# Moving the preparation of the indices into round 0, and the node chain from round 0 to rounds 1, 2, 4, 5 and 6

## The edit

The preparation of pair k+1 is done inside pair k of round 0, on PE and DVE between the edge work. Round 0 has no node chain any more: its gathered source rows are stored in a new DRAM table `x_src`, and the chain takes them from there in round 1. So the chain lies in rounds 1, 2, 4, 5 and 6 instead of 0, 1, 2, 4, 5 and the first two pairs of 6, and two further steps after the edge pairs of round 6 let its last pairs run out. The slot columns are computed beside the last pair of round 0, the other columns after it. The `radial` blocks are dealt to rounds 0 to 5 (5, 4, 4, 5, 4, 3) instead of 0 to 6 (4, 4, 4, 4, 3, 3, 3).

```diff
         table = [dram(f"table{r}", (E + 1 if r < 3 else 2 * E, D)) for r in range(8)]
         edge_w = dram("edge_w", (E, D))
+        x_src = dram("x_src", (E, D))
         root_dram = dram("root_dram", (3, E), BF16)
...
-        CHAIN_AT = {r: PAIRS * (n + 1) - 1 for r, n in enumerate((0, 1, 2, 2, 3, 4, 5))}
+        CHAIN_AT = {r: PAIRS * n - 1 for r, n in enumerate((0, 1, 2, 2, 3, 4))}
         FREED = {0: 0, 3: 1, 7: 2, 8: 3}
-        CHAIN = {0: 0, 1: 1, 2: 2, 4: 3, 5: 4, 6: 5}
+        CHAIN = {1: 0, 2: 1, 4: 2, 5: 3, 6: 4}
         ALONE = (3, 7)
-        PEELED = {0: 3, 1: 3, 6: 3}
+        PEELED = {1: 3, 2: 3}
+        DRAIN = 2
...
-                self.beside = r not in ALONE and not (r == 6 and not self.third)
+                self.beside = r not in ALONE
+                self.edges = not isinstance(k, int) or k < PAIRS
...
+        AFTER = {0: range(0, 5), 1: range(5, 9), 2: range(9, 13), 3: range(13, 18), 4: range(18, 22),
+                 5: range(22, 25)}
+        assert AFTER[5].stop == PAIRS
         SPAN = WIDE // C
...
                         body(r, k, Parts(r, k, peeled + i))
+                if r == 6:
+                    for k in range(PAIRS, PAIRS + DRAIN):
+                        body(r, k, Parts(r, k))
                 if finish:
                     finish(r)
+
+        def round_0(eng, body0):
+
+            body0(0)
+            with eng.Fori(1, PAIRS - 1) as k:
+                body0(k)
+            body0(PAIRS - 1)
 
         block = ctx.enter_context(nc.Block())
...
+            def keep_source(k, b):
+                wait_dma(sp, got_src[b], k + 1, 16 * J)
+                transfer(sp, edge_rows(x_src, 2 * k + b), g_src[b][:, :, :], put_xs[b])
+
+            def keep_edges(k, b):
+                wait(sp, "e_rdy", 2 * k + b, sep=True)
+                transfer(sp, edge_rows(table[0], 2 * k + b), e_out[b][:, :, :], put_e[b])
+
+            def stores_0(k):
+                more = not isinstance(k, int) or k + 2 < PAIRS
+                keep_source(k, 0)
+                if not isinstance(k, int) or k:
+                    keep_edges(k - 1, 1)
+                if more:
+                    prep_load(k + 2, 0)
+                keep_source(k, 1)
+                if more:
+                    prep_load(k + 2, 1)
+                keep_edges(k, 0)
+            stores_0(0)
+            with sp.Fori(1, PAIRS - 2) as k:
+                stores_0(k)
+            stores_0(PAIRS - 2)
+            stores_0(PAIRS - 1)
+            keep_edges(PAIRS - 1, 1)
 
...
-                    if part.first == NODE:
+                    if part.first:
 
                         wait(sp, "x_T", 2 * part.K + b - 2, sep=True)
-                        transfer(sp, x_in[b][:, :, :], node_rows(a["x"], 2 * (part.K - PAIRS) + b), got_x[b])
-                    if r in selfs:
+                        rows_of = edge_rows(x_src, 2 * part.K + b) if part.first == SRC else \
+                            node_rows(a["x"], 2 * (part.K - PAIRS) + b)
+                        transfer(sp, x_in[b][:, :, :], rows_of, got_x[b])
+                    if r in selfs and part.edges:
                         if r == 3:
                             if not isinstance(k, int) or k:
                                 wait(sp, "e_var", 2 * PAIRS + g - 2, sep=True)
...
@@ -538,6 +582,9 @@
                     if k + 1 < PAIRS:
                         loads(r, k + 1, Parts(r, k + 1))
                     stores(r, k, Parts(r, k))
+                if r == 6:
+                    for k in range(PAIRS, PAIRS + DRAIN):
+                        stores(r, k, Parts(r, k))
 
...
@@ -607,7 +654,8 @@
                 for b in range(2):
                     g = 2 * k + b
                     if r == 0:
-                        wait(pool, "x_T", G + b - 2)
+                        wait(pool, "s_T", G + b - 2)
+                        wait_dma(pool, put_xs[b], k, LOAD)
                         gather(g_src_all[b], a["x"], column(index, g), got_src[b])
                         wait(pool, "e_T", G + b - 2)
                         gather(g_dst_all[b], a["x"], column("dst", g), got_dst[b])
...
-            def find(k):
+            def find(k, b):
+                g = 2 * k + b
+                bank = ps[find_bank[b]]
+                pe.wait_ge(s["p_mask"], 3 * g + 3)
+                pe.wait_ge(s["p_count"], g + 1)
+                if not isinstance(k, int) or k:
+                    pe.wait_ge(s["p_found"], g - 1)
+                fr = bank[0:P, 0:FOUND].rearrange("p (j c) -> p j c", j=J)
+                for j in range(J):
+                    for h in range(2):
+                        mm(fr[:, j, :], step_u[h][b][:, j * P:(j + 1) * P], diff[:, h, :],
+                           start=(h == 0), stop=(h == 1))
+                for j in range(J):
...
+            def body0(k):
+
                 for b in range(2):
                     g = 2 * k + b
-                    pe.wait_ge(s["p_mask"], 3 * g + 3)
-                    pe.wait_ge(s["p_count"], g + 1)
-                    if not isinstance(k, int):
-                        pe.wait_ge(s["p_found"], g - 1)
-                    fr = ps[find_bank[b]][0:P, 0:J * (P + 1)].rearrange("p (j c) -> p j c", j=J)
-                    for j in range(J):
-                        for h in range(2):
-                            mm(fr[:, j, :], step_u[h][b][:, j * P:(j + 1) * P], diff[:, h, :],
-                               start=(h == 0), stop=(h == 1))
-                    for j in range(J):
-                        i = mm(ps[count_bank[b]][0:P, j:j + 1], cnt_row[b][:, j * P:(j + 1) * P], ident[:, 0:1],
-                               start=True, stop=True)
-                    i.then_inc(s["p_find"], 1)
-            find(0)
...
-                for i in (1, 2):
-                    find(step * 2 + i)
-            pe.wait_ge(s["p_found"], 2 * PAIRS)
+                    wait(pe, "e_mean", g - 2)
+                    wait_dma(pe, got_src[b], k + 1, 16 * J)
+                    to_cols(src_bank[b], lambda j: g_src[b][:, j, :]).then_inc(s["s_T"], 1)
+                    wait(pe, "e_ps_free", g - 2)
+                    wait_dma(pe, got_dst[b], k + 1, 16 * J)
+                    to_cols(dst_bank[b], lambda j: g_dst[b][:, j, :]).then_inc(s["e_T"], 1)
+                    wait(pe, "e_dT_sb", g)
+                    by_rows(dst_bank[b], xdT[b], w_sage_self[:, :], bias=0)
+                    wait(pe, "scan", g)
+                    by_rows(src_bank[b], run[b], w_sage_neigh[:, :]).then_inc(s["e_rows"], 1)
+                    if not isinstance(k, int) or k + 1 < PAIRS:
+                        find(k + 1, b)
+
+            for b in range(2):
+                find(0, b)
+            round_0(pe, body0)
...
-                    edge_in(B)
-                    sage(B)
-                    local_rows(A, 2)
-                    local_rows(B, 1)
-                    gcn2(B)
-                    edge_out(B)
-                    local_rows(B, 2)
-                else:
-                    sage(B)
-                    edge_in(B)
-                    local_rows(A, 2)
-                    local_rows(B, 1)
-                    edge_out(B)
-                    gcn2(B)
-                    local_rows(B, 2)
+                edge_in(B)
+                sage(B)
+                local_rows(A, 2)
+                local_rows(B, 1)
...
@@ -930,6 +976,7 @@
                         mm(ps["h2"][:, 0:C], mw1[:, :], hid1[(i - 1) % 2], start=True, stop=True
                            ).then_inc(s["m2_ps"], 1)
 
+            radial(0)
...
+            def body0(k):
+
+                def dst_cols(b):
+                    g = 2 * k + b
+                    wait(act, "e_T", g)
+                    wait(act, "e_rows", g - 2)
+                    f(xdT[b][:, :], ps[dst_bank[b]][:, 0:C], ACT.Copy).then_inc(s["e_dT_sb"], 1)
+
+                def mean(b):
+                    g = 2 * k + b
+                    wait(act, "e_rows", g)
+                    wait(act, "cnt_col", k)
+                    wait(act, "e_ps_free", g - 2, sep=True)
+                    by_col(e1[b], rows(src_bank[b]), "rcnt", g).then_inc(s["e_mean"], 1)
+
+                wait(act, "cnt_col", k)
+                f(col["sq1"][:, bass.ds(2 * J * k, 2 * J)], col["cnt"][:, bass.ds(2 * J * k, 2 * J)], ACT.Sqrt
+                  ).then_inc(s["cnt_root"], 1)
+                dst_cols(0)
+                if not isinstance(k, int) or k:
+                    edge_2(0, k - 1, 1)
+                mean(0)
+                edge_2(0, k, 0)
+                dst_cols(1)
+                mean(1)
+
+            round_0(act, body0)
+            edge_2(0, PAIRS - 1, 1)
+            act.wait_ge(s["cols"], 2)
+            f(col["root"][:, :], col["deg"][:, :], ACT.Sqrt).then_inc(s["setup_act"], 1)
+            f(col["tmpa"][:, :], col["dstf"][:, :], ACT.Sqrt).then_inc(s["setup_act"], 1)
+            radial(0)
             act.wait_ge(s["cols"], 3)
             rounds(act, body, finish)
 
...
```

(133 more changed lines are left out.)

184 lines of the change are left out of this document (53 added, 131 removed).

## What the kernel has to compute

```python
x = _layernorm(x + sage(x, W, b, src, dst))          # mean of x[src] over each run of equal dst
x = _layernorm(x + lightgcn(edge_index, x))          # three sparse propagations
x = _layernorm(x + gcn3(x, W1, b1, W2, b2, W3, b3))  # x@W, propagate, relu; three times; one more propagate
x = _layernorm(x + tensor_messages(x, edge_attr_3, edge_weight, src, dst, ...))
# every propagation: jax.ops.segment_sum(h[src] * norm[:, None], dst), with self loops in gcn3
```

## The kernel as it stood

| | before |
|---|---|
| time, median of 3 | 4018.62 us (3996.04 to 4037.83) |
| the profiled execution, its span | 4023.67 us, 4021.9 us |
| busy share of the span | PE 71%, DVE 75%, ACT 53%, POOL 56% |
| granted clock of TensorE, mean | 0.827 |

### Profiler output for the unedited kernel

How to read it: one execution, slowest core, us unless ns; L and a number is a source line. 1 busy time by engine, 2 the same in 40 slices (tenths; PEclk the granted TensorE clock), 3 DMA queues, 4 the chain that set the end, 5 groups by cost and what they waited for, 6 DMA issues and landing times.

```text
span 4021.9 us, 77728 instructions
## 1 busy us (share of the span) xinstructions
PE 2857.1 (71%) x16252; PEld 2232.7 (56%) x16252; DVE 3008.2 (75%) x10081; ACT 2121.9 (53%) x5521; POOL 2234.9 (56%) x2217
## 2 busy tenths in 40 slices
PE   4997787788888888332499989999766532366665
PEld 4996666666665666222277666676555322244443
DVE  6888888858996897677678886888433588676666
ACT  0005777769997998221278776777422455411111
POOL 2006777746663665555345534555377566477776
PEclk9758999989998999555599998999777555577777
DMA  4334766668776877899755554555455466433332
GB/s 89 91 84 120 196 186 188 190 163 165 154 155 120 158 152 151 161 177 170 161 157 162 166 149 139 167 162 167 116 155 153 131 155 156 122 100 98 97 99 78
DMA packets 786722, 579.25 MB, mean 144 GB/s; under 512 B 88045, under 2 KB 701261, under 8 KB 786556
## 3 DMA queue, kind: packets, MB, share of 16 engines
q1 hardware_dynamic: 716236, 435.85, 38.8%
q0 software_dynamic: 70400, 142.50, 20.7%
HBM read 336.17 MB, written 243.66 MB: 144 GB/s over the span
## 4 chain that ended last, share of the span: by engine, by line
DVE 28%; POOL 21%; issue 19%; PE 13%; ACT 8%; DMA 5%; SPq 3%; DVEq 2%; ACTq 1%; POOLq 0%
POOL g_src L594 12%; POOL g_dst L594 5%; POOL out_dram L648 4%; DVE run L1506 4%; DVE u_st L1455 3%; DVE v_sb L1550 3%; DMA loc<-table 3%; DVE v_sb L1547 3%; SPq L301 2%; ACT e_out L998 2%; DVE z_st L1455 2%; PE ps_h L704 2%; ACT x_out L998 2%; DVE u_mv L1458 2%; PE ps_e L704 2%
## 5 line engine op out<-in xcount | busy, mean ns | idle before, releaser
L594 POOL DMA_INDIRECT g_src<-table,index_slot_or_local x1000 | 982.4, 982 | 803.7 <-PE ps_e L670 411.2
L594 POOL DMA_INDIRECT g_src<-table,index_slot_or_zero x600 | 629.8, 1050 | 495.4 <-issue 165.3
L1506 DVE TENSOR_TENSOR_SCAN run<-mask,run,ps_e 128x500 f32<-128x500 f32 (+1 forms) x225 | 281.9, 1253 | 324.9 <-PE ps_e L670 295.7
L998 ACT ACTIVATE x_out<-v_sb,u_nb,u_rs 125x128 f32<-125x128 f32 x1000 | 412.3, 498 | 0.0
L594 POOL DMA_INDIRECT g_src<-in_x_dram,index_src x200 | 214.3, 1072 | 352.0 <-PE ps_xT L670 264.0
L675 PE MATMUL ps_r<-ident,run 128*125 128x128 f32 x400 | 94.8, 375 | 357.5 <-DVE run L1506 357.3
L810 PE MATMUL ps_h<-x2T,w_gcn 128*128 128x500 f32 x500 | 261.3, 604 | 72.8 <-ACT x2T L998 56.4
L675 PEld LDWEIGHTS ps_r<-ident,run 128*125 128x125 f32 x400 | 71.5, 252 | 414.9 <-DVE run L1506 414.0
L681 PEld LDWEIGHTS ps_h<-w_gcn,h2T 128*125 128x125 f32 x2000 | 257.6, 192 | 68.1 <-issue 64.4
L681 PEld LDWEIGHTS ps_z<-w_sage_self,xT 128*125 128x125 f32 x2000 | 248.6, 188 | 50.4 <-issue 34.1
L670 PE MATMUL ps_e<-ident,g_src 125*128 125x125 f32 x1100 | 197.9, 310 | 109.0 <-DMA g_src<-table,index_slot_or_local 89.4
(11 more groups left out here) (285 smaller groups left out, 7674.8 us busy)
## 6 DMA issues: line engine op xcount, KB each, us to landing
table<-e_out SPq DMA_DIRECT2D x400, 224.0 KB
g_dst<-table SPq DMA_DIRECT2D x300, 224.0 KB
x_in<-in_x_dram SPq DMA_DIRECT2D x200, 224.0 KB
out_dram<-x_out SPq DMA_DIRECT2D x200, 224.0 KB
table<-loc SPq DMA_DIRECT2D x150, 224.0 KB
loc<-table SPq DMA_DIRECT2D x150, 224.0 KB
g_src<-table,index_slot_or_local POOLq DMA_INDIRECT x1000
work<-in_dst_ext_dram SPq DMA_DIRECT2D x50, 250.5 KB
```

The costliest lines, as they stand in the source:

```text
L594: pool.indirect_dma_start(out=dst[:, j, :], out_offset=None, in_=src, in_offset=bass.IndirectOffsetOnAxis(ap=index[:, j:j + 1], axis=0)).t ...
L998: return nc.scalar.activation(out_, in_, func, bias=bias, scale=scale)
L1506: v.tensor_tensor_scan(run[b][:, :], mask[:, bass.ds(g * C, C)], xT[b][:, :] if r == 0 else ps[e_bank(r, b)][:, 0:C], run[1 - b][:, C - 1: ...
```

## Measured

Run time went up by 1.1%.

| | before | after |
|---|---|---|
| time, median of 9 each | 4019.14 us (3996.04 to 4037.83) | 4052.10 us (4041.05 to 4063.93) |
| the profiled execution, its span | 4021.9 us | 4050.3 us |

The ratio is 1.011, with a 95% interval of 1.0085 to 1.0135: the change makes the kernel slower by about 1%; whether by more than 1% the interval leaves open. The prediction was 4085 us with a range of 3960 to 4170.

The account below looks back on a forecast made before the run. Preparation bound by TensorE, round 0 by GpSimd, then hand-overs; round 1 by transfers with contention. 4018 - 185 + 120 + 5 + 120 + 15 - 8 = 4085 us, range 3960 to 4170.

Parts of the forecast that it names:

- gain spent twice: Whole kernel: the preparation's gain is spent twice, as the chain leaves the round that hid it; 4018 becomes 4085 us.
- Preparation and round 0: forecast minus 185 us: Start through round 0: separate preparation removed, round 0 at 23 to 24 us a pair; ends near 665 instead of 848 us.
- Round 1: forecast plus 120 us: Round 1: four more stores a pair, 2.05 MB, 6.5 us on top of 9.8; 18 us a pair with contention.
- Round 6: forecast plus 127 us: Round 6: 23 pairs with the chain at 15 not 10 us, plus 120; last steps 15; fewer radial blocks minus 8.
- The other side: Round 0 GpSimd-paced at 20.5 us (minus 265), round 1 at 16 (plus 75): 3960 us; faster by over 1% had 0.2.

## Looking back

### Why the prediction was right in direction and wrong in two of its terms

The main cause of the outcome: the node chain of the source rows lay in round 0, which GpSimd's gathers paced (they and the gaps between them were the whole chain of waits from 500 to 700 us), and there it was free. Taking it out made room for the preparation, which ended round 0 254 us earlier (first radial matmul at 593.8 us instead of 847.9), but the displaced 25 pairs of the chain came back as 137 us in round 1 and 139 us in round 6. With 6 us over the other stages that is the 28 us by which the profiled execution is longer; by the medians it is 4052.1 against 4019.1 us, a ratio of 1.011 (1.0085 to 1.0135). That accounting, gain spent twice, was the prediction's, and it held.

That the forecast of 4085 us came within 33 us of the median is in part luck: the gain of round 0 was forecast 69 us too small, and against it stood 17 us too little in round 1, 4 in round 6 and about 10 in rounds 3, 4, 5 and 8, for which nothing was forecast.

**Preparation and round 0: forecast minus 185 us, measured minus 254.** The prediction had round 0 fall back from GpSimd's pace (21.6 us a pair) to 23 to 24 us, held by hand-overs among the engines. It stayed at 21.1. The step that failed is the price of the preparation on TensorE: it was taken as 5.04 us a block from the separate stage, where 16 matmuls took 3.71 us at half speed. Among other work the same 16 take 1.91 us at the higher level, with the counts 2.8 us a block, and 3.2 us on the mean from 100 to 500 us. That is 3.7 us a pair less, which would bring the middle of the forecast, 23.5 us, to 19.8 (an estimate). The hand-overs do form a bound, but under GpSimd's: with the destination gathers left out, half of GpSimd's work in the round, the pair took 20.0 us.

**Round 1: forecast plus 120 us, measured plus 137; the size was near, the reason wrong.** The prediction priced the extra stores (four a block, 2.05 MB a pair) by their bytes on the DMA engines. The bytes are not the bound. With ScalarE's relu put ahead of the edge rows, the DMA engines were 96% busy and the pair took 18.2 us; with one of the seven transfers a block nearly left out as well, they were 82% busy and the pair still took 18.2 us. Two other things pace it. The first is the fixed order: TensorE stood 1.90 us a pair for the relu and ran at half speed behind it; with the relu ahead the stage took 484.2 instead of 511.5 us, 27 of the 137 (16 to 29 against all runs with the old order). The second shows below that, and is not the work that the copies give TensorE and ScalarE, since with three quarters of the local copies gone as well it took 483.7 us. It follows the issue and landing of the local stores, for which a single set of buffers waits: with the stores unsplit, the same bytes in fewer transfers, the stage took 679.4 us, and SyncE, which issues them all, waited for results in 0.8 of 200 us. In the kernel with the source loads nearly left out it waited in 10.3 of 200 us, so its own issuing, 28 transfers a pair, is the likeliest bound of the 18.2 us. That the remaining 110 us are wholly this was not shown, as no run made the stores be issued or land sooner.

**Round 6: forecast plus 127 us with its two last steps and the radial blocks, measured plus 131 (139 in round 6, minus 8 behind it).** The size was right, by taking the pace of round 5. What it hides is where the time comes from. With the chain cut out of round 6 again, its stage fell only from 435.0 to 404.9 us: 14.5 us a pair, TensorE at the lower level (0.50) and all blocks through one PSUM bank. With the old order and two banks as well it was 291.2 us. So without a chain the mixed order and its one bank cost 114 us over the round's own order with two banks, and the chain on top of them only about 30 us. This split holds in that sequence: with the chain TensorE ran at the higher level (1.00), and the chain beside the old order was not run, so what it would cost there is open.

**The other side**, round 0 at 20.5 us and round 1 at 16, came true in its first half: minus 254 of its minus 265. Round 1 held the rest back.

### What to carry to other kernels

Before moving work out of a stage, ask which engine paced that stage: work that was hidden there can cost its full price where there is no such slack (here 137 and 139 us). Price a moved piece at the speed that it will have in its new place; matmuls read from a stage where TensorE ran at its lower clock took 3.2 us a block instead of 5.04 among other work. A busy share of 96% is no proof of a bound: take a part of the load away and see whether the pace moves.

### What the hardware showed that was not expected

- A granted clock of 1.00 can mean that there is no record. In the kernel before, the column reads 1.00 at 100 us and 0.50 at 160 us, with the same work:

```profile
160.00:170.00 10.00, 10.00 (x50) 10.00 (x49) 8.81 (x23) 0.00 (x0) 0.00 (x0) 0.50 0.35 92
100.00:110.00 10.00, 10.00 (x50) 10.00 (x49) 8.80 (x23) 0.00 (x0) 0.00 (x0) 1.00 0.48 89
```

  The trace's first clock record begins at 141 us, just where the 16 matmuls go from 3.71 to 1.98 us. From 57 to 141 us the durations show the lower level, though TensorE was busy all the time. From the first record on, clock and durations go together: 1.00 to 147.8 us, 0.50 to 205.8 us, 1.00 to 212.7 us. So the mean of 0.827 counts 84 us of lower clock as full speed. The Trainium skill, TensorE: Matmul & The Clock Gate, section "Seeing it yourself", warns that the clock events of a trace have been unreliable; in this stage they agree with the durations wherever there are any.
- Unsplit stores of 125 partitions held up the issues behind them. With the local stores in one transfer each instead of one of 112 and one of 13 partitions, a store issued close behind another took a median of 2156 ns to issue instead of 418, while one with no such store close ahead of it took 264 to 268. Round 1 went from 18.2 to 26 us a pair while the DMA share fell from 0.96 to 0.60. The Trainium skill, DMA: Bandwidth & Descriptors, section "Why a DMA increments its semaphore by 16 and not by 1", says that a transfer runs on the largest number of engines up to 16 that divides the slowest dimension of both its sides, which for 125 would be 5 and for 112 is 16. The lower share would fit; how many engines each transfer used no row here shows.
